# TensorE order in the image phase, table load and banks in the token phase, expert weights and result rows in other transfers

## The chip, the cores and the metric

The kernel runs on one core of a Trainium2 chip. The metric is the device time of one execution in microseconds (us). TensorE multiplies matrices from SBUF into PSUM, VectorE and ScalarE work on elements, GpSimd works on elements in SBUF and issues indirect transfers, SyncE issues transfers. In views of the trace these are PE (PEld for its weight loads, PEldq for its sequencer), DVE, ACT, POOL and SP.

## The reference, cut to what matters

```python
x = x + conv(_gn(x))                      # 16 images of 16x16 tokens, 128 channels: group norm, q/k/v, 8x8 windows,
                                          # 16 heads: softmax(q k^T + bias + mask) v, projection
t = _to_tokens(x)
t = t + attn(_ln_t(t))                    # 8 heads; 32 queries of each head chosen by top_k of a sampled score; residual,
                                          # norm, feed-forward 512, norm
t = t + moe(_ln_t(t))                     # 2 shared experts; 8 routed ones, top 2 of a softmax gate
# moe:  top_v, top_i = top_k(softmax(t @ gate_w.T + gate_b), 2)
#       routed = sum over the 2 chosen experts of top_v * (gelu(t @ rw1.T + rb1) @ rw2.T + rb2)
```

## The kernel before

All five engines run hand-written streams that meet at counted semaphores; the order of each stream is the order of its code.

**Image phase.** One step per image (`step` on each engine, a loop over images 4 to 14, the others written out) works on three images at once: the newest (`new`: query/key products `qk` in four parts f = 0 to 3, alternately into PSUM banks B and A, window scores, softmax), the one before (`mid`: transposes of its probabilities `probs_tr` in four quarters j, product with v, projection, residual and its mean and variance) and the one before that (`old`: its normalised rows `norm_apply`, transposed in `norm_tr`, and projections for the sampled score). TensorE's order in a step was: qk 0, qk 1, probs_tr (all four quarters; the last two need the second half of the probabilities, which GpSimd scales, semaphore p_ready), qk 2, qk 3, norm_tr, first half of the scores, further products. ScalarE copies PSUM out in that order and makes `norm_apply` (L714) from a scale and an offset. The scale is a power on GpSimd (`norm`, L502), the offset `ln_off` is made from it on VectorE (`norm_offset`, L1444). From image 4 on GpSimd also splits a weight matrix (`split_up`, L547) behind the power, and SyncE's loop waits for that split before it stores the split, loads the next matrix and the next image, and stores the two halves of `pack` (k and v of an earlier image, L347, and its residual and norm, L340). ScalarE (L726) and VectorE (L1464) write the next k and v into `pack` behind the first of these.

**Token phase.** `body(it)` works on image it in the attention, it-1 in the feed-forward block, it-2 in routing and the shared experts, it-3 in their last products. Of the attention: `xtop_mm` selects tokens (L1143, into bank B, which also held the attention's result, so it waits for res1, the residual that VectorE reads from B), ScalarE copies xtop (L803), `qtop_mm` (L1148, bank A), VectorE's bdq (L1622), scores, `att_exp` on ScalarE (L808, exponentials), VectorE's scaling, `patt_tr` (L1163). Between bdq and the maximum of the scores VectorE makes xf, the normalised residual (L1677, two operations). GpSimd adds biases beside it (L591 and others). `last_norm` (L829) normalises the routed image into rowb, which GpSimd scatters by slot (`send`, L611, two transfers for each of two choices) and from which `tnt_tr` transposes; it waits for nc_off, which VectorE makes behind xf, and for the sends of the image before (`sent`). ScalarE's Gelu and Exp live in different tables, so both are loaded in an iteration; a table load stands ahead of the first function that needs it.

**Expert phase.** The routed rows lie in `slot_scratch`, sorted by expert, in 40 tiles of 256 rows. Tiles are taken in four runs of ten: the tile in turn j of buffer b is number 10b + j, so the four buffers of `wbuf` belong to different places of the list. At the end of the token phase VectorE makes the plan (L1832 to L1865). For each tile: SyncE loads the rows (`slots_in`, L464, from an address that it reads into a register, L460); TensorE transposes them (`turn_rows`, L1305), ScalarE and VectorE split the transpose, TensorE makes the two halves of the hidden layer (`ups`, L914 to L916), ScalarE the Gelu (L889), TensorE the second products of the tile before (`downs`, L1330), VectorE adds the bias (L1888). GpSimd scatters the 256 result rows (`give_back`, L661, two transfers) and then loads the weights for the tile after three others (`weights`, L653), by an index that lies out of range, so that nothing is moved, where the expert in that buffer stays.

**Tail.** SyncE reads the result rows back in two transfers of 8 images, VectorE adds both choices, weighted, to the sum (L1920, 64 operations), SyncE stores image by image.

The lines that set the load of weights and its place on GpSimd:

```python
for i in range(ROT, NTILE):
    give_back(i - ROT, i % ROT)      # waits for yb, two indirect transfers
    weights(i, i % ROT)              # waits for yb and acts of tile i - ROT
```

## Time and profile before

| | |
|---|---|
| median of 3 runs | 962.66 us (956.3 to 964.41) |
| the profiled execution | 961.09 us, span 959.2 us |
| PE busy | 743.7 us (78% of the span) |
| DVE, ACT, POOL busy | 561.5, 433.2, 447.3 us |
| mean granted TensorE clock | 0.927 |

The span runs from the first to the last instruction. Busy times are means over stages with different limits; a stage is read from its timeline (what started when) and from the chain of work that ended last, which is followed back from the last instruction through whatever released each one. A row of the timeline has a start, a duration, the engine, the line of the kernel, the operation and, in brackets, how long the engine had been idle and what ended that.

### The profile page before, as it was taken

The numbers are of one execution on the slowest core, as the hardware profiler recorded it, in microseconds if no ns is written. First come the engines' busy times: TensorE is split into PE (matmuls) and PEld (weight loads), VectorE is DVE, ScalarE is ACT, GpSimd is POOL, SyncE is SP. The second block draws the span as 40 slices with busy tenths as digits, with TensorE's granted clock in tenths as the row PEclk, the third lists the DMA queues.
The fourth block names the chain that finished last, engine by engine and source line by source line (L and its number), as shares of the span: only waits on it lengthen the run. The fifth ranks groups of instructions, "written<-read, shape, count | busy, mean of one in ns | idle before, by whom it ended". The sixth has DMA issues, their size and how long they took to land.

```text
span 959.2 us, 24996 instructions
## 1 busy us (share of the span) xinstructions
PE 743.7 (78%) x8884; PEld 673.0 (70%) x8884; DVE 561.5 (59%) x1837; ACT 433.2 (45%) x925; POOL 447.3 (47%) x465
## 2 busy tenths in 40 slices
PE   0689988889888883678888888888878488989860
PEld 0578777777777772457887787887777388979750
DVE  1677777787787754247767667767665132222217
ACT  1344455544555531125554556554544254555420
POOL 0444556555556530123455533455433276776750
PEclk9898999999999996579999999999989798999985
DMA  9735366554466543211111111111100533232336
GB/s 284 143 55 115 62 134 128 132 143 107 107 138 124 130 82 129 58 39 46 54 56 50 51 54 44 55 55 50 49 13 14 184 103 117 71 96 85 97 108 239
DMA packets 89594, 91.13 MB, mean 95 GB/s; under 512 B 13613, under 2 KB 73777, under 8 KB 89553
## 3 DMA queue, kind: packets, MB, share of 16 engines
q1 hardware_dynamic: 44112, 53.75, 17.9%
q10 hardware_dynamic: 35072, 18.11, 12.3%
q0 software_dynamic: 10368, 18.74, 5.9%
q8 instruction: 25, 0.41, 0.2%
q14 instruction: 17, 0.13, 0.1%
HBM read 71.51 MB, written 47.29 MB: 124 GB/s over the span
## 4 chain that ended last, share of the span: by engine, by line
issue 26%; PE 24%; POOL 18%; DVE 18%; ACT 6%; DMA 6%; POOLq 1%; DVEq 1%; SPq 0%; ACTq 0%
POOL probs_sp L530 4%; POOL back_scratch L661 3%; POOL slot_scratch L611 3%; POOL probs_sp L534 3%; PE psum L914 3%; PE psum L1330 2%; PE psum L915 2%; PE psum L916 2%; DMA wbuf<-expert_scratch,w_cur 2%; PE psum L1143 2%; DVE gsum L1417 2%; ACT L808 2%; DVE acc_all L1920 2%; POOL wbuf L653 2%; PE psum L1132 1%
## 5 line engine op out<-in xcount | busy, mean ns | idle before, releaser
L611 POOL DMA_INDIRECT slot_scratch<-rowb,slot_i x64 | 68.2, 1066 | 167.5 <-DVE slot_i L1757 154.7
L530 POOL TENSOR_TENSOR probs_sp<-probs_sp,gmax 128x1024 f32<-128x1024 f32 x32 | 60.9, 1902 | 115.0 <-DVE gmax L1412 115.0
L661 POOL DMA_INDIRECT back_scratch<-ybuf,dest x80 | 79.2, 991 | 51.1 <-DVE ybuf L1888 27.5
L889 ACT ACTIVATE probs_sp<-psum,wbuf 128x256 f32<-128x256 f32 x160 | 66.7, 471 | 70.7 <-PE psum L916 70.6
L1330 PE MATMUL psum<-wbuf,probs_sp 128*128 128x128 f32 x640 | 79.1, 278 | 0.0
L1330 PEld LDWEIGHTS psum<-wbuf,probs_sp 128*128 128x128 f32 x640 | 76.0, 195 | 0.0
L1869 DVE TENSOR_TENSOR xt_lo<-psum,xt_hi 128x256 fp32r<-128x256 f32 x40 | 17.0, 424 | 98.5 <-ACT xt_hi L884 98.5
L534 POOL TENSOR_TENSOR probs_sp<-probs_sp,grec 128x1024 f32<-128x1024 f32 x32 | 60.9, 1903 | 28.0 <-DVE grec L1419 28.0
L1132 PE MATMUL psum<-ew,probs_sp 128*128 128x128 f32 x512 | 68.6, 280 | 0.1
L1132 PEld LDWEIGHTS psum<-ew,probs_sp 128*128 128x128 f32 x512 | 65.4, 196 | 1.8 <-ACT probs_sp L789 0.5
L914 PE MATMUL psum<-xt_hi,wbuf 128*128 128x256 f32 x160 | 50.7, 317 | 19.5 <-DMA wbuf<-expert_scratch,w_cur 17.3
L1404 DVE TENSOR_TENSOR probs_sp<-psum,bias 128x512 f32<-128x512 f32 x64 | 41.1, 684 | 41.5 <-PE psum L961 41.5
L699 ACT ACTIVATE probs_sp<-probs_sp 128x1024 f32<-128x1024 f32 x32 | 33.8, 1057 | 52.0 <-POOL probs_sp L530 52.0
L789 ACT ACTIVATE probs_sp<-psum,cols 128x256 f32<-128x256 f32 x128 | 50.3, 474 | 10.7 <-PE psum L916 10.6
L914 PE MATMUL psum<-xn_hi,wqk_hi 128*128 128x256 f32 x128 | 40.6, 317 | 13.7 <-DVE xn_lo L1394 13.7
L914 PEld LDWEIGHTS psum<-xt_hi,wbuf 128*128 128x128 f32 x160 | 31.7, 198 | 24.9 <-issue 20.2
L653 POOL DMA_INDIRECT wbuf<-expert_scratch,w_cur x40 | 41.7, 1043 | 12.2 <-issue 12.2
L916 PE MATMUL psum<-xt_hi,wbuf 128*128 128x256 f32 x160 | 46.9, 293 | 0.0
L915 PE MATMUL psum<-xt_lo,wbuf 128*128 128x256 f32 x160 | 46.8, 293 | 0.0
L982 PE MATMUL psum<-const,probs_sp 128*128 128x128 f32 x256 | 34.0, 278 | 12.4 <-POOL probs_sp L534 12.4
L982 PEld LDWEIGHTS psum<-const,probs_sp 128*128 128x128 f32 x256 | 28.6, 142 | 15.7 <-issue 12.5
L1412 DVE TENSOR_REDUCE gmax<-probs_sp 128x16 f32<-128x1024 f32 x32 | 38.9, 1216 | 0.6
(271 smaller groups left out, 2272.0 us busy)
## 6 DMA issues: line engine op xcount, KB each, us to landing
slot_scratch<-pad ACTq DMA_DIRECT2D x16, 1105.0 KB, 9.5
keep_scratch<-pack SPq DMA_DIRECT2D x32, 256.0 KB, 2.6
xall<-keep_scratch SPq DMA_DIRECT2D x64, 128.0 KB, 2.2
expert_scratch<-wbuf SPq DMA_DIRECT2D x11, 512.0 KB, 2.9
xbuf<-slot_scratch SPq DMA_DIRECT2D x40, 130.0 KB, 2.2
xall<-rank_scratch SPq DMA_DIRECT2D x64, 64.0 KB, 1.9
up_raw<-in_up SPq DMA_DIRECT2D x11, 256.0 KB, 3.2
expert_scratch<-in_ew SPq DMA_DIRECT2D x10, 256.0 KB
```

The source lines that it names most:

```text
L530: inc(pool.tensor_tensor(half_probs(hj), half_probs(hj), per_row(gmax, hj), ALU.subtract), "p_sub")
L534: inc(pool.tensor_tensor(half_probs(hj), half_probs(hj), per_row(grec, hj), ALU.mult), "p_ready")
L611: pool.indirect_dma_start(d_rows_of[:, :], bass.IndirectOffsetOnAxis(ap=slot_i[:, k, t:t + 1], axis=0), rowb[:, t, :], None, bounds_check= ...
L653: pool.indirect_dma_start(wbuf[:, b, :], None, d_tab[0:NE * P, :], bass.IndirectOffsetOnAxis(ap=w_cur[:, b:b + 1], axis=0), bounds_check=N ...
L661: pool.indirect_dma_start(d_back[:, :], bass.IndirectOffsetOnAxis(ap=dest[:, b, s:s + 1], axis=0), ybuf[:, b, s, :], None, bounds_check=IM ...
L889: ins = act.activation(acts_of[b][:, c, :], psum[:, hh, (c % 2) * SPAN:(c % 2 + 1) * SPAN], ACT.Gelu, bias=wbuf[:, b, W_B1 + c:W_B1 + c + 1])
L914: pe.matmul(dst, w_hi, x_hi, start=True, stop=False)
L915: pe.matmul(dst, w_hi, x_lo, start=False, stop=False)
L916: return pe.matmul(dst, w_lo, x_hi, start=False, stop=True)
L982: ins = pe.transpose(psum[:, j, across(b)], prob[:, j, across(b)], ident)
L1132: ins = pe.matmul(psum[:, 2, across(t)], hid[:, k, c, across(t)], ew2[:, k, c, :], start=(k == 0 and c == 0), stop=(k == 1 and c == FCH - 1))
L1330: ins = pe.matmul(psum[:, 2 + b, across(s)], acts_of[b][:, c, across(s)], wbuf[:, b, W_UP + c * DIM:W_UP + (c + 1) * DIM], start=(c == 0), ...
```

## The change

1. *Image phase.* `probs_tr` is cut in two: TensorE's order is qk 0, qk 1, quarters 0 and 1, qk 2, quarters 2 and 3, qk 3. ScalarE copies in that order. `ln_off` is made on GpSimd behind the power, from a negated mean (`ln_neg`) that VectorE makes ahead of the variance.
2. *Token phase.* `xtop_mm` goes to bank A and waits for `cdiff` of the image before; `qtop_mm` goes to bank B and waits for res1. ScalarE runs an Exp on one column (`one_exp`) behind the copy of xtop. `last_norm` writes a buffer of its own (`rown`), and a later copy (`rows_out`) puts it into rowb; the sends wait for that copy.
3. *Experts.* SyncE loads the four first experts' weights, then, in a loop of 8 events from a table that VectorE makes, the weights of each change of expert when the buffer's old tile is written; TensorE reads from a table how many of these it needs (`need_of`) and waits for that count. GpSimd only scatters result rows. The loads of rows are issued by ScalarE.
4. *Tail.* Result rows come back in four transfers of 4 images, two from each of SyncE and ScalarE; ScalarE scales the second choice; VectorE adds the first, weighted, and then the scaled second in one operation for 4 images; four stores.

```diff
 def norm(im):
     pool.wait_ge(S["ln_ve"], im + 1)
     power(ln_rstd[:, :], ln_ve[:, :], "ln_rstd")
+    pool.wait_ge(S["ln_rstd"], 2 * im + 1)
+    inc(pool.tensor_tensor(ln_off[:, :], ln_neg[:, :], ln_rstd[:, :], ALU.mult), "ln_rstd")
...
 def norm_apply(im):
-    act.wait_ge(S["ln_c"], 5 * im + 5)
+    act.wait_ge(S["ln_rstd"], 2 * im + 2)
...
     if mid:
-        probs_tr(im - 1)
+        probs_tr(im - 1, 0)
     if new:
         qk(im, 2)
+    if mid:
+        probs_tr(im - 1, 1)
+    if new:
         qk(im, 3)
...
 def xtop_mm(im):
-    after(pe, "res1", im)
+    after(pe, "cdiff", im)
...
-        ins = pe.matmul(B[:, 0:TOK], kv[:, 0, across(t)], hot[:, t, :], start=(t == 0), stop=(t == 1))
+        ins = pe.matmul(A[:, 0:TOK], kv[:, 0, across(t)], hot[:, t, :], start=(t == 0), stop=(t == 1))
...
 def qtop_mm(im):
     pe.wait_ge(S["xtop"], im + 1)
-    inc(pe.matmul(A[:, 0:TOK], attw[:, 0, :], xtop[:, 0:TOK], start=True, stop=True), "qtop_mm")
+    after(pe, "res1", im)
+    inc(pe.matmul(B[:, 0:TOK], attw[:, 0, :], xtop[:, 0:TOK], start=True, stop=True), "qtop_mm")
...
     if attend:
         xtop_out(a)
+    if attend:
+        act.activation(one_exp[:, :], one_exp[:, :], ACT.Exp, scale=0.0)
...
+with sp.Fori(0, CHANGES) as n:
+    done = sp.value_load(event_of[0:1, 0, one(n)], min_val=1, max_val=NTILE)
+    home = sp.value_load(event_of[0:1, 1, one(n)], min_val=0, max_val=(ROT - 1) * W_ROW)
+    at = sp.value_load(event_of[0:1, 2, one(n)], min_val=0, max_val=NE * P - P)
+    sp.wait_ge(S["yb"], done)
+    sp.wait_ge(S["w_new"], 16 * n + 1)
+    sp.dma_start(wbuf[:, :, :].rearrange("p b f -> p (b f)")[:, bass.ds(home, W_ROW)],
+                 d_tab[bass.ds(at, P), :]).then_inc(S["w_new"], 16)
...
-for i in range(ROT, NTILE):
-    give_back(i - ROT, i % ROT)
-    weights(i, i % ROT)
-for i in range(NTILE - ROT, NTILE):
+for i in range(NTILE):
     give_back(i, i % ROT)
...
 if hh == 0:
-    pe.wait_ge(S[f"wg{b}"], 16 * j + 16)
+    if isinstance(j, int) and j == 0:
+        pe.wait_ge(S[f"wg{b}"], 16)
+    else:
+        needed = pe.value_load(need_of[0:1, one((j - 1) * ROT + b)], min_val=1,
+                               max_val=16 * CHANGES + 1)
+        pe.wait_ge(S["w_new"], needed)
...
 with act.Fori(0, RUN - 1) as j:
     for b in range(ROT):
         tile(j * ROT + b, b)
+        slots_in(j + 1, b)
...
+def mixed(n):
+    dve.wait_ge(S[f"xg{n}"], 16 * RUN + 16)
...
+    all4 = acc_all[:, n * BACK:(n + 1) * BACK, :].rearrange("p i (t c) -> p (i t) c", t=TILES)
+    inc(dve.tensor_tensor(all4, all4, back_of(n).rearrange("p i (t k c) -> p (i t) k c", t=TILES, k=PICKS)
+                          [:, :, 1, :], ALU.add), "mixed")
```

TensorE's stream in the loop of the image phase, before. L982 are transposes of probabilities (4 for each quarter), L914 to L916 the three products that make one 256-column block of qk, L1024 the transposes of norm_tr.

```order
L982 MATMUL psum<-const,probs_sp 128x128 [waits p_ready]
L982 MATMUL psum<-const,probs_sp 128x128 x7
L976 REGISTER_ALU
L315 REGISTER_ALU [waits p_ready]
L982 MATMUL psum<-const,probs_sp 128x128 [waits score]
L982 MATMUL psum<-const,probs_sp 128x128 x3
L982 MATMUL psum<-const,probs_sp 128x128 [waits x1_done]
L982 MATMUL psum<-const,probs_sp 128x128 x3
L940 ISA
L914 MATMUL psum<-xn_hi,wqk_hi 128x256 [waits qk_sb]
```

And of the change, the same place (L1021 are the transposes, L953 to L955 the products).

```order
L1021 MATMUL psum<-const,probs_sp 128x128 [waits p_ready]
L1021 MATMUL psum<-const,probs_sp 128x128 x7
L979 ISA
L953 MATMUL psum<-xn_hi,wqk_hi 128x256 [waits qk_sb]
L954 MATMUL psum<-xn_lo,wqk_hi 128x256
L955 MATMUL psum<-xn_hi,wqk_lo 128x256
...
L1015 REGISTER_ALU
L335 REGISTER_ALU [waits p_ready]
L1021 MATMUL psum<-const,probs_sp 128x128 [waits score]
L1021 MATMUL psum<-const,probs_sp 128x128 x3
```

The six products of qk 2 now stand between the two waits for p_ready; those of qk 3 still follow the last quarter.

ScalarE's stream in the loop of the token phase, before, from the copy of xtop to the exponentials.

```order
L803 ACTIVATE xtop<-psum 128x256 [waits xtop_mm]
L825 ISA
L315 REGISTER_ALU [waits nc]
L829 ACTIVATE rowb<-x,nc_off,nc_rs 128x128 [waits tnt_mm,sent]
L829 ACTIVATE rowb<-x,nc_off,nc_rs 128x128
L833 REGISTER_ALU
L834 ACTIVATE tnt<-psum 128x256 [waits tnt_mm]
L822 ACTIVATE xft_hi<-psum 128x256 [waits xft_mm]
L808 ACT_TABLE_LOAD
L808 ACTIVATE xall,ssum<-psum,nmax 128x256 [waits nmax]
```

And of the change, the same place.

```order
L805 ACTIVATE xtop<-psum 128x256 [waits xtop_mm]
L856 ACT_TABLE_LOAD
L856 ACTIVATE one_exp<-one_exp 128x1
L827 ISA
L335 REGISTER_ALU [waits tnt_mm,nc]
L831 ACTIVATE rown<-x,nc_off,nc_rs 128x128 [waits tn]
L831 ACTIVATE rown<-x,nc_off,nc_rs 128x128
L840 REGISTER_ALU
L841 ACTIVATE tnt<-psum 128x256 [waits tnt_mm]
L824 ACTIVATE xft_hi<-psum 128x256 [waits xft_mm]
L810 ACTIVATE xall,ssum<-psum,nmax 128x256 [waits nmax]
```

The table load went from the exponentials to a place ahead of last_norm, and the wait for `sent` left that line.

TensorE's stream between two tiles of the expert phase, in the change (L1378 is downs, L953 the first product of ups).

```order
L1378 MATMUL psum<-wbuf,probs_sp 128x128 [waits acts]
L1378 MATMUL psum<-wbuf,probs_sp 128x128 x7
L1358 ISA
L1358 TENSOR_LOAD need_of
L1358 ISA x2
L1361 REGISTER_ALU [waits w_new]
L1363 ISA [waits turn_lo]
L953 MATMUL psum<-xt_hi,wbuf 128x256 [waits acts]
```

The read of `need_of` into a register and the wait for `w_new` stand where the wait for the buffer's own load (`wg0` to `wg3`) stood.

## Rows read from the trace of the kernel before

**Rows 1.** The page, chain that ended last: share of the span by engine.
```profile
issue 26%; PE 24%; POOL 18%; DVE 18%; ACT 6%; DMA 6%; POOLq 1%; DVEq 1%; SPq 0%; ACTq 0%
```

**Rows 2.** Timeline, image phase: start us, duration us, engine, line, operation, count, [idle before].
```profile
252.94 1.16 PE L961 MATMUL psum<-heads_sp 32*64 32x64 f32 x64
...
269.48 0.70 POOL L502 TENSOR_TENSOR ln_rstd<-ln_ve,const 128x2 f32<-128x2 f32 x1 [0.57 <-DVE ln_ve L1439]
270.14 1.29 POOL L547 TENSOR_TENSOR wbuf<-up_raw,wbuf 128x512 fp32r<-128x512 f32 x1
270.16 0.60 ACT L704 ACTIVATE probs_sp<-psum 128x512 f32<-128x512 f32 x1 [1.28 <-PE psum L982]
270.21 1.24 DVE L1444 SCALAR_TENSOR_TENSOR ln_off<-ln_mv,ln_rstd 128x2 f32<-128x2 f32 x1 [0.81 <-POOL ln_rstd L502]
271.48 0.88 ACT L714 ACTIVATE pack<-pack,ln_off,ln_rstd 128x128 f32<-128x128 f32 x2
273.22 1.16 PE L961 MATMUL psum<-heads_sp 32*64 32x64 f32 x64
```

**Rows 3.** Timeline, one iteration of the token phase, same columns.
```profile
569.64 0.48 DVE L1622 SCALAR_TENSOR_TENSOR xall<-psum,cols,const 128x256 f32<-128x256 f32 x1 [0.72 <-PE psum L1148]
569.88 0.73 POOL L591 TENSOR_TENSOR x1b<-xall,rows 128x256 f32<-128x256 f32 x1
570.04 0.98 DVE L1677 SCALAR_TENSOR_TENSOR wqk<-wqk,na_rs,rows 128x128 f32<-128x128 f32 x2
573.35 1.28 ACT L808 ACT_TABLE_LOAD   x1
576.57 0.66 PE L1163 MATMUL psum<-const,xall 128*128 128x128 f32 x4 [0.95 <-DVE xall L1636]
```

**Rows 4.** Groups by line: count, busy us, mean ns, idle before.
```profile
L808 ACT ACT_TABLE_LOAD x13 | 16.7, 1283 | 0.2
```

**Rows 5.** Chain in order of time, expert phase: start us, duration us, what.
```profile
767.36 1.79 PE psum L1330 x16
770.79 1.79 PE psum L1330 x16
...
842.37 1.05 POOL wbuf L653
846.32 1.05 POOL wbuf L653
858.15 5.34 DMA wbuf<-expert_scratch,w_cur
...
922.64 3.58 PE psum L1330 x32
```

**Rows 6.** Timeline, image phase: the store of pack and two writers of pack.
```profile
253.50 0.36 SPq L347 DMA_DIRECT2D keep_scratch<-pack  x1
256.12 0.47 ACT L726 ACTIVATE pack<-psum,cols 128x256 f32<-128x256 f32 x1 [0.23 <-DMA keep_scratch<-pack]
257.12 0.41 DVE L1464 TENSOR_TENSOR pack<-psum,rows 128x256 f32<-128x256 f32 x1
```

**Rows 7.** Chain in order of time, start of the experts and tail.
```profile
748.52 7.30 DMA xbuf<-slot_scratch
...
940.14 16.63 DVE acc_all L1920 x63
```

**Rows 8.** Stretches: A:B, length, busy us of PE, PEld, DVE, ACT, POOL, granted clock, DMA.
```profile
767.00:781.00 14.00, 13.93 (x120) 13.59 (x119) 7.14 (x28) 8.77 (x21) 10.91 (x11) 1.00 0.24 64
793.40:796.40 3.00, 3.00 (x20) 3.00 (x19) 0.65 (x3) 1.11 (x3) 1.00 (x1) 0.64 0.47 120
```

**Rows 9.** Sequencer instructions of two lines: count, duration ns min/median/max, first and last start.
```profile
L460 SPq TENSOR_LOAD <-row_idx x40: 263/270/503, 747.5 to 902.9; - x40
...
L1352 PEldq MOVE  x1: 29/29/29, 785.3 to 785.3; - x1
```

**Rows 10.** Timeline of PE at the end of the first pass of the loop.
```profile
785.47 1.95 PE L1330 MATMUL psum<-wbuf,probs_sp 128*128 128x128 f32 x16
```

More of the change, by code:

```diff
@@ L488, in _ @@
+            all_back(sp)
+            for n in range(0, IMGS // BACK, 2):
+                load_back(sp, n)
+            for n in range(IMGS // BACK):
+                sp.wait_ge(S["mixed"], n + 1)
+                sp.dma_start(out.rearrange("i p t -> p i t")[:, n * BACK:(n + 1) * BACK, :],
+                             acc_all[:, n * BACK:(n + 1) * BACK, :]).then_inc(S["stored"], 16)
+            sp.wait_ge(S["stored"], 16 * (IMGS // BACK))
         @block.gpsimd
@@ L862, in body @@
                 if mix:
+                    rows_out(x)
                     gelu(x, 0, 0)
@@ L899, in _ @@
             gate_exp()
+            act.wait_ge(S["setup"], 30)
+            act.wait_ge(S["sent"], 16 * PICKS * TILES * IMGS)
+            act.wait_ge(S["filled"], 16 * IMGS)
+            for b in range(ROT):
+                slots_in(0, b, held=False)
             turn_out(0, 0)
@@ L970, in v_proj, with probs_tr @@
                 inc(product((A, B)[t], xv_hi[:, across(t)], xv_lo[:, across(t)], wv_hi[:, :], wv_lo[:, :]), "v_mm")
-            def probs_tr(im):
-                for j in range(HGRP):
+            def probs_tr(im, half):
+                for j in (2 * half, 2 * half + 1):
                     if j % 2 == 0:
@@ L1551, in _ @@
             inc(ins, "setup")
-            inc(dve.tensor_scalar(w_part[:, :], part_f[:, :], float(P), None, ALU.add), "setup")
+            for j in range(RUN - 1):
+                ins = dve.tensor_scalar(w_home[:, j * ROT:(j + 1) * ROT], free_f[:, 0:ROT], float(W_ROW), None, ALU.mult)
+            inc(ins, "setup")
             for s in range(PER):
@@ L1865, in _ @@
                                   own_at[:, :].unsqueeze(1).broadcast_to([P, NTILE, PER]), ALU.add), "setup")
+            inc(dve.tensor_tensor_scan(w_need[:, :], w_new[:, :], pk_zero[:, 0:NTILE - ROT], 0.0, ALU.add, ALU.add),
+                "setup")
+            inc(dve.memset(nothing[:, :], 0.0), "w_new")
+            changed = [P, CHANGES, NTILE - ROT]
+            which = past[:, :, :].rearrange("p a b -> p (a b)")[:, 0:CHANGES * (NTILE - ROT)]\
+                .rearrange("p (n k) -> p n k", n=CHANGES)
@@ new lines, in _ @@
+            value = past_j[:, :, :].rearrange("p a b -> p (a b)")[:, 0:CHANGES * (NTILE - ROT)]\
+                .rearrange("p (n k) -> p n k", n=CHANGES)
+            dve.wait_ge(S["setup"], 30)
+            dve.tensor_scalar(need_of[:, :], w_need[0:1, :], 16.0, 1.0, ALU.mult, ALU.add)
+            inc(dve.tensor_tensor(which, w_need[:, :].unsqueeze(1).broadcast_to(changed),
+                                  free_f[:, 1:CHANGES + 1].unsqueeze(2).broadcast_to(changed), ALU.is_equal), "setup")
```

203 lines of the change are left out of this document (112 added, 91 removed).

## The prediction, made before the changed kernel was run

> **What bounds the kernel now.** I read the chain of work that ended last first: no engine holds more than 26% of it, and the biggest share is "issue" [rows 1]. So the time is made of hand-overs, and each stage has to be read alone. The timeline gives four of them: 16 images in the image phase (about 24 to 371 us), 16 in the token phase (380 to 745), 40 expert tiles (756 to 926), and a tail.
>
> *Image phase.* Two successive score blocks of TensorE start at 252.94 and 273.22 [rows 2]: 20.28 us for one image. What holds the second one back is read from the same rows. GpSimd's power (L502) ends at 270.18, VectorE's tiny ln_off (L1444, 2 columns) then takes 1.24 us, because GpSimd's L547 runs from 270.14 to 271.43 beside it; ScalarE's norm_apply (L714) starts at 271.48, 0.03 us after it ends, TensorE's transposes of its result (norm_tr) come after, and the scores behind them.
>
> *Token phase.* The reader is to see a chain through the attention: the query product waited for the residual, so VectorE stood 0.72 us before L1622; the two xf operations (L1677) last 0.98 us beside GpSimd's L591; the Exp table is loaded (1.28 us) just before the exponentials; and TensorE stands 0.95 us before the transposes L1163 that use them [rows 3]. That load occurs 13 times at that line [rows 4].
>
> *Expert phase.* Where TensorE has all it wants, one tile follows the other every 3.43 us (767.36 to 770.79); where GpSimd is last, every 3.95 us (842.37 to 846.32) [rows 5]. GpSimd issues three indirect transfers for each tile, two for result rows and one for weights.
>
> **The change part by part.** The sum is made against the profiled execution, 961.1 us (span 959.2), which lies 1.6 us below the median of the three runs shown.
>
> *1. Image phase.* ln_off moves to GpSimd behind the power; VectorE only makes the negated mean, before the variance that starts the power (about 0.1 us). A GpSimd multiplication of two columns is not in the trace: below nothing isn't possible, above lies the power itself, 0.70 us [rows 2]; I take 0.35, since the power does more for each element. Then ScalarE may start at 270.18 + 0.1 + 0.1 + 0.35 = 270.73, 0.75 us sooner. It can use that only because the order changes with it: with TensorE doing query/key part 2 while it waits for the second half of the probabilities, and part 3 after the second transposes, ScalarE's queue has its third copy of the transposes in front of norm_apply, and that ends at 270.75 too (it is released by the same transposes as before). So 0.73 us for an image, and VectorE, which follows the scores without idling, passes it on. It is not all kept. GpSimd's L547 comes 0.5 us later now, behind the multiplication, and SyncE's queue waits for it before it stores the pack (253.50). ScalarE already waited 0.23 us for that store at 256.12, and VectorE writes the same pack at 257.12 [rows 6]. Later by 0.5 the store lands at about 256.6; VectorE, 0.73 sooner, wants it at 256.4. It loses some 0.27. By the code, 11 loop steps split a weight and 3 more have all three images in flight without it: 11 x 0.46 + 3 x 0.73 = **7 us**. With a multiplication of 0.70 it is 2, with one of nearly nothing 10.
>
> *2. Token phase.* The dummy Exp puts the table load behind ScalarE's copy of xtop, where it waits for nc_off. The copy comes before the product that L1622 (569.64) waits for, nc_off after xf's end at 571.02: there are at least 1.38 us for it, and more once that product moves up; it is covered. Its 1.28 us don't all count: TensorE's wait of 0.95 us before L1163 is all that is taken from the path, then TensorE itself is last [rows 3]. The exchange of banks lets the selection product start behind the previous image's cdiff, not behind res1, so VectorE's 0.72 us before L1622 go [rows 3]. What becomes of it depends on xf: GpSimd's L591 holds until 570.61, and xf, which used to end at 571.02, may still be kept until about 570.8 (gain 0.2) or slip in before it (gain 0.7). I take 0.5 in the middle. TensorE's gate and feed-forward work starts that much sooner, so the two add: 0.95 + 0.5 = 1.45 us in 13 iterations, 18.9, and about 0.7 us in each of the two before them (banks alone), 1.4: **20 us**. Ends: 13 x 0.95 + 13 x 0.2 = 15, and 13 x 1.67 + 2 = 24. rown and rows_out add one copy on ScalarE (0.88 us at most, as L714's two [rows 2]) ahead of the Gelu table load. The sends that wait for it also wait for slots that VectorE makes behind the next products, so it is hidden; without that cover it costs its own length.
>
> *3. Start of the experts.* The first four weight loads leave from SyncE's queue as soon as the plan exists, not behind GpSimd's sends, 1 to 2 us sooner; the first row load took 7.30 us among them [rows 7]. Gain between nothing and half of that, about 4, taken **1.5**, the middle of the earlier issue. The new tables on VectorE, a dozen operations of at most 288 columns, lie in the time in which it waits for that load.
>
> *4. Expert tiles.* From 770.79 to 922.64 are 36 tiles: 151.85 us, 4.22 each [rows 5]. GpSimd keeps two issues of the three, 3.95 x 2/3 = 2.6 us, under TensorE's 3.43. 36 x 3.43 = 123.5. To add: a weight load takes 5.34 us with GpSimd's issue in it [rows 5]; it now starts when the old tile is written (0.5 us after its products) and has two tiles, 6.86 us, so one alone is hidden; loads that wait for each other can cost 0 to 3, taken 1. Loop heads, 9 x 0.25, 2.3. That makes 126.8: **25 us**. The number of bytes loaded is no part of it: the code before already skips an unchanged expert's rows by an index out of range; what goes is the issue.
>
> Two things are added on queues that matter. ScalarE now issues the row loads: a register read (0.27 us at the median, 0.50 at most, on SyncE [rows 9]) and an issue. It is busy 8.77 of 14.00 us in a stretch of four tiles [rows 8], so 1.3 us a tile are free. TensorE reads a register for each of 36 tiles. Is that on the path? Its queue reached the loop's first register move at 785.3, while the 16 products queued before it ran from 785.47 to 787.42 [rows 9, 10]; so its sequencer is at least 2 us ahead of its array, and a read of 0.27 to 0.50 us is hidden. I take 0; exposed, it is 36 x 0.50 = 18 us at most by these rows.
>
> A page speaks against this step. The Trainium skill, DMA: Bandwidth & Descriptors, section Latency and other measured facts, gives a tensor_load a floor of about 600 ns. If that were exposed on each tile, the estimate from it would be 36 x 0.6 = 22 us and the total 928. By the same skill, TensorE: Matmul & The Clock Gate, first table, TensorE's queue is 64 deep; 16 products with their 16 weight loads fit into it, and the total stays what it is. The row on the move at 785.3 agrees with the second.
>
> *5. Tail.* VectorE's 64 operations took 16.63 us, 0.26 each [rows 7]. Half go to ScalarE, which has 32 scalings beside them (two of a like form, L714, took 0.88 us [rows 2], so 14 us). VectorE keeps 32 x 0.26 = 8.3 and gets four additions of 1024 columns, each between 0 and 2.1 (the eight that it replaces), taken 1.2; with a wait of about 0.3 each, 14.3. Gain 2.3. The last store is four times as large: 0 to 2 us more, taken 1. **1.3 us**, from -1 to 3. The reads of the result rows are shared by two queues now, which I leave at nothing.
>
> Sum: 7 + 20 + 1.5 + 25 + 1.3 = 54.8; 961.1 - 54.8 = **906 us**.
>
> **Rivals.** (A) *TensorE's register read is exposed*: the tile beat becomes 3.43 + 0.27 to 0.50, so the expert part loses 10 to 18 and the total is 916 to 924. For it: nothing like it stands in TensorE's stream before. Against it: [rows 9, 10]. (B) *The hand-overs only move*: in the image phase the pack's store takes all of the gain (it already was waited for), in the token phase xf and TensorE do; then 2 + 13 x 0.5 = 8 us instead of 27, and 925. For it: each of these waits has a next one within 0.3 us. (C) *More*: the multiplication is short, xf slips in, the first rows land 4 us sooner, the tail gives 3: 961.1 - (10 + 24 + 4 + 26 + 3) = 894. (D) *Slower than before*: the register read empties TensorE for long enough in every tile that the granted clock falls. The trace has such a place: after the wait of the load at 785.46, the granted clock of 793.4 to 796.4 was 0.64 of full speed, partly at 1.2 GHz [rows 8]. At that clock a tile takes 3.43 / 0.64 = 5.36 us, 36 x 1.93 = 69 more than forecast, 975. It turns the sign from 55 / 36 = 1.5 us a tile. Against it: a gap of 3 us did that, not one of half a microsecond. (E) *It doesn't do what it says*: the load of a tile is empty already where the expert stays, so no byte is saved; if another queue, the row loads on ScalarE, now sets the same 3.95 us, part 4 is worth only 36 x (4.22 - 3.95) = 10 us, total 921.
>
> **How the numbers follow.** Forecast 0.58 (898 to 914 by its own bounds); A 0.13; B 0.09; E 0.07; C 0.10; D 0.03. The likeliest gives 906. To leave out no more than 2 in 10 the range reaches from 893 to 925, which takes in A, most of C and E, and B's edge. About 1% is what a measurement of this kernel tells from no change: faster 0.95, within 1% 0.02, slower 0.03.
>
> **What would show it.** Image phase: score blocks 19.5 to 19.9 us apart, norm_apply right behind the third copy, and a wait of VectorE for the pack's store. Token phase: a period near 19.1, the Exp load in ScalarE's idle time before last_norm, no wait of TensorE before the transposes. Experts: 3.4 to 3.6 us a tile and no gap of TensorE before the first product of a tile; a gap of 0.3 us or more there is rival A, a granted clock below 1 behind it D. Tail: VectorE's additions waiting for ScalarE. I am wrong if the tile beat stays at 3.9, or if either phase keeps its period.

## The result, and the profile after

The changed kernel took 923.54 us (median of 4 executions, 919.2 to 935.98) against 961.64 us before (4, 956.3 to 964.41): ratio 0.9595, 95% interval 0.9532 to 0.9658. The execution of 935.98 us, whose mean granted clock was 0.887 against 0.906 to 0.912 in the others, is left out of the ratio. The forecast was 906 us with a range of 893 to 925: the sign and the range held, but 38 us came of the 55 that the sum had. The profiled execution took 924.3 us (span 922.4). By stage:

| us | before | after | difference | forecast |
|---|---|---|---|---|
| to the last power of the image phase | 361.9 | 359.6 | -2.4 | -7 |
| from there to the last scatter of token rows | 383.3 | 373.6 | -9.7 | -20 |
| from there to the first tile's xt_lo (VectorE, split of its rows) | 11.95 | 14.47 | +2.5 | -1.5 |
| from the first tile to the fourth | 10.66 | 12.12 | +1.5 | 0 |
| the other 36 | 152.07 | 125.82 | -26.3 | -25 |
| from the last to the end | 39.28 | 36.86 | -2.4 | -1.3 |

The page after, TensorE's busy time and the chain by engine, which answers to [rows 1]:

```profile
PE 745.1 (81%) x8884; PEld 683.2 (74%) x8885; DVE 553.0 (60%) x1794; ACT 449.8 (49%) x990; POOL 407.7 (44%) x442
...
PE 34%; issue 20%; POOL 19%; DVE 16%; DMA 5%; ACT 3%; POOLq 1%; SPq 0%; DVEq 0%; ACTq 0%
```

TensorE's part of the chain rose from 24% to 34%, and its busy time from 743.7 to 745.1 us, though it has the same products and fewer waits. Why shows in stretches of one iteration of the token phase each, from one first scatter to the next (columns as in [rows 8]; the granted clock is the third number from the end):

```profile
469.48:488.43 18.95, 16.93 (x132) 15.93 (x132) 14.54 (x60) 11.79 (x28) 9.29 (x11) 1.00 0.20 56
570.78:591.35 20.57, 18.55 (x133) 17.57 (x132) 14.54 (x60) 11.90 (x28) 9.30 (x11) 0.92 0.17 51
```

Before, the same stretch was:

```profile
540.60:561.12 20.52, 17.37 (x133) 16.07 (x132) 14.14 (x60) 11.27 (x26) 9.30 (x12) 1.00 0.17 51
```

So the change made an iteration 1.57 us shorter (forecast: 1.45), and from 488 us on, in ten iterations of 13, 1.62 us went again: every engine but TensorE and its weight loads (PEld) is busy as long as in the short one, within 0.11 us. Half microseconds inside the longer iteration:

```profile
580.30:580.80 0.50, 0.00 (x0) 0.00 (x0) 0.50 (x3) 0.17 (x1) 0.28 (x1) 1.00 0.00 0
581.80:582.30 0.50, 0.50 (x3) 0.50 (x4) 0.00 (x0) 0.00 (x0) 0.00 (x0) 0.50 0.82 262
584.30:584.80 0.50, 0.50 (x5) 0.50 (x4) 0.48 (x2) 0.09 (x1) 0.00 (x0) 0.50 0.00 0
585.30:585.80 0.50, 0.50 (x7) 0.50 (x6) 0.47 (x3) 0.00 (x0) 0.00 (x0) 1.00 0.00 0
```

From 581.6 to 585.0 the granted clock was 0.50 (1.2 GHz). What TensorE did ahead of it, and what the fall costs, stands in its timeline:

```profile
577.44 1.05 PE L1174 MATMUL psum<-ew,probs_sp 128*128 128x128 f32 x8
579.02 1.13 PE L1197 MATMUL psum<-xall 128*128 128x256 f32 x4 [0.53 <-DVE xall L1665]
581.64 0.69 PE L1265 MATMUL psum<-const,rown 128*128 128x128 f32 x2 [1.49 <-ACT rown L831]
...
582.55 1.91 PE L1174 MATMUL psum<-ew,probs_sp 128*128 128x128 f32 x8
```

Two waits, 0.53 and 1.49 us, with 1.13 us of products between them; then eight products that took 1.05 us before the waits take 1.91. Before the change TensorE's waits were 1.38, 0.84 and 0.95 us, spread over the iteration. But the short iterations up to 488 us have the same two waits at the same place and keep full speed, as this row of the short one shows. So the waits alone don't decide it.

```profile
480.34 0.43 PE L1265 MATMUL psum<-const,rown 128*128 128x128 f32 x2 [1.49 <-ACT rown L831]
```

The image phase, GpSimd's powers, the new ln_off, ScalarE's third copy of the transposes (L704), norm_apply and VectorE's wait for the store of pack, which answer to [rows 2, 6]:

```profile
246.79 0.70 POOL L516 TENSOR_TENSOR ln_rstd<-ln_ve,const 128x2 f32<-128x2 f32 x1 [0.63 <-DVE ln_ve L1488]
247.57 0.20 POOL L554 TENSOR_TENSOR ln_off<-ln_neg,ln_rstd 128x2 f32<-128x2 f32 x1
247.41 0.60 ACT L704 ACTIVATE probs_sp<-psum 128x512 f32<-128x512 f32 x1 [0.69 <-PE psum L1021]
247.91 0.87 ACT L714 ACTIVATE pack<-pack,ln_off,ln_rstd 128x128 f32<-128x128 f32 x2
254.25 0.42 DVE L1507 TENSOR_TENSOR pack<-psum,rows 128x256 f32<-128x256 f32 x1 [0.35 <-DMA keep_scratch<-pack]
266.69 0.70 POOL L516 TENSOR_TENSOR ln_rstd<-ln_ve,const 128x2 f32<-128x2 f32 x1 [0.63 <-DVE ln_ve L1488]
287.61 0.70 POOL L516 TENSOR_TENSOR ln_rstd<-ln_ve,const 128x2 f32<-128x2 f32 x1 [0.63 <-DVE ln_ve L1488]
```

The multiplication took 0.20 us. norm_apply starts 0.14 us behind it, as the third copy ends. One step is 19.90 us, the next 20.92: from 185 us on every second one lost a microsecond at a granted clock of 0.92 (1.5 us at 0.84 in the last). The kernel before had two such steps too, 21.76 and 21.77 us at 0.84 and 0.92 against its usual 20.28.

The start of the experts, the last scatter, the four weight loads, the row loads and TensorE's first transposes, after:

```profile
733.12 1.14 POOL L628 DMA_INDIRECT slot_scratch<-rowb,slot_i  x1 [0.30 <-issue]
733.36 3.75 SPq L480 DMA_DIRECT2D wbuf<-expert_scratch  x4
739.80 3.55 ACTq L910 DMA_DIRECT2D xbuf<-slot_scratch  x4
746.40 0.66 PE L1348 MATMUL psum<-const,xbuf 128*128 128x128 f32 x2 [13.95 <-DMA xbuf<-slot_scratch]
```

13.28 us from the scatter to the transposes, against 10.76 before. The scatter itself landed after 5.71 us, against 2.28 before. The chain over the expert tiles, which answers to [rows 5]:

```profile
762.68 1.79 PE psum L1378 x16
766.12 1.79 PE psum L1378 x16
...
888.29 3.58 PE psum L1378 x32
```

From 762.68 to 888.29 are 36 tiles: 3.49 us each, against 4.22 before and 3.52 forecast. In the tail, which answers to [rows 7]:

```profile
905.22 4.78 ACT L942 ACTIVATE xall<-xall,cw_all 128x128 f32<-128x128 f32 x16 [16.04 <-DMA xall<-back_scratch]
905.27 2.19 DVE L1991 SCALAR_TENSOR_TENSOR acc_all<-xall,cw_all,acc_all 128x128 f32<-128x128 f32 x8 [12.95 <-DMA xall<-back_scratch]
907.77 1.23 DVE L1998 TENSOR_TENSOR acc_all<-acc_all,xall 128x1024 f32<-128x1024 f32 x1 [0.31 <-ACT xall L942]
...
917.85 1.22 DVE L1998 TENSOR_TENSOR acc_all<-acc_all,heads_sp 128x1024 f32<-128x1024 f32 x1
```

A wait of 0.3 us is left for the first addition alone, and an addition takes 1.23 us (forecast: 1.2).

### The profile page after: what moved, and what is told of

Its sections match the earlier page's. It is cut to its first block, busy times and chain, and to the rows that moved or that the text cites. A ratio compares the mean times of both kernels' runs of the same rounds, so it can differ in the third digit from the quotient of the medians.

```text
span 922.4 us, 25229 instructions
## 1 busy us (share of the span) xinstructions
PE 745.1 (81%) x8884; PEld 683.2 (74%) x8885; DVE 553.0 (60%) x1794; ACT 449.8 (49%) x990; POOL 407.7 (44%) x442
## 4 chain that ended last, share of the span: by engine, by line
PE 34%; issue 20%; POOL 19%; DVE 16%; DMA 5%; ACT 3%; POOLq 1%; SPq 0%; DVEq 0%; ACTq 0%
PE psum L1378 7%; POOL slot_scratch L628 5%; PE psum L953 5%; POOL probs_sp L544 5%; PE psum L954 4%; PE psum L955 4%; POOL probs_sp L548 3%; PE psum L1174 3%; DVE wqk L1720 2%; DVE gsum L1465 2%; DMA wbuf<-expert_scratch 1%; DMA samp_i<-in_samp 1%; POOL nc_rs L516 1%; ACT rown L831 1%; DVE probs_sp L1452 1%
## 5 line engine op out<-in xcount | busy, mean ns | idle before, releaser
L1378 PE MATMUL psum<-wbuf,probs_sp 128*128 128x128 f32 x640 | 77.9, 275 | 0.0
L1174 PE MATMUL psum<-ew,probs_sp 128*128 128x128 f32 x512 | 77.2, 302 | 0.1
L1174 PEld LDWEIGHTS psum<-ew,probs_sp 128*128 128x128 f32 x512 | 73.9, 218 | 1.9 <-ACT probs_sp L791 0.5
L1378 PEld LDWEIGHTS psum<-wbuf,probs_sp 128*128 128x128 f32 x640 | 74.7, 192 | 0.0
L953 PE MATMUL psum<-xn_hi,wqk_hi 128*128 128x256 f32 x128 | 41.5, 324 | 14.5 <-DVE xn_lo L1442 14.5
L953 PE MATMUL psum<-xt_hi,wbuf 128*128 128x256 f32 x160 | 49.7, 311 | 3.3 <-issue 1.2
L955 PE MATMUL psum<-xt_hi,wbuf 128*128 128x256 f32 x160 | 46.1, 288 | 0.0
L1000 PE MATMUL psum<-heads_sp 32*64 32x64 f32 x2048 | 39.1, 227 | 2.3 <-ACT heads_sp L688 1.4
L953 PE MATMUL psum<-tnt_hi,up_hi 128*128 128x256 f32 x128 | 39.9, 312 | 0.2 <-ACT probs_sp L799 0.2
L1465 DVE TENSOR_REDUCE gsum<-probs_sp 128x16 f32<-128x1024 f32 x32 | 38.7, 1208 | 0.9 <-ACT probs_sp L699 0.9
L1000 PEld LDWEIGHTS psum<-heads_sp 32*64 32x64 f32 x2048 | 34.7, 140 | 5.7 <-issue 2.3
```

Of the source, the lines that this page charges most:

```text
L953: pe.matmul(dst, w_hi, x_hi, start=True, stop=False)
L955: return pe.matmul(dst, w_lo, x_hi, start=False, stop=True)
L1000: ins = pe.matmul(psum[ww * WTOK:(ww + 1) * WTOK, j, col:col + WTOK], qt[r, c, at], kt[r, c, at], start=True, stop=True, tile_position=(j ...
L1174: ins = pe.matmul(psum[:, 2, across(t)], hid[:, k, c, across(t)], ew2[:, k, c, :], start=(k == 0 and c == 0), stop=(k == 1 and c == FCH - 1))
L1378: ins = pe.matmul(psum[:, 2 + b, across(s)], acts_of[b][:, c, across(s)], wbuf[:, b, W_UP + c * DIM:W_UP + (c + 1) * DIM], start=(c == 0), ...
L1465: inc(dve.tensor_reduce(gsum[:, at], half_probs(hj), AX.X, ALU.add), "grec")
```

## Experiments

**Does the clock hold the token phase back?** TensorE's longest wait filled with products that nobody uses:

```diff
+                if attend and mix:
+                    idle_products(B[:, 256:384], 11)    # 11 transposes of the identity
                 if mix:
                     tnt_tr(x)
```

> The changed kernel with 11 extra transposes of a constant (128x128, about 0.11 us each, their result is read by nobody) on TensorE in each full iteration of the token phase, behind the attention's score products, where it idled 1.49 us before the transposes of rown. Theory 1 (clock): the iterations of 20.57 us are those in which TensorE, after two idle pieces of 0.53 and 1.49 us, was granted 1.2 GHz for some 3.4 us; with the second piece filled the clock stays at full speed, every iteration takes 18.95 us, the phase gets some 11 x 1.6 = 17.6 us shorter: about 906 us. Theory 2 (another chain holds the period at 20.5 and the lower clock only used its slack): granted clock near 1.00, period still about 20.5, total about 923 us. Theory 3 (the extra products get in the way of the real ones): period above 20.6, total above 925 us.

Measured: 905.36, 905.69, 919.88 and 927.02 us, at mean granted clocks of 0.927, 0.929, 0.907 and 0.890. In the profiled one (905.36) the 13 iterations of the loop take 18.94 to 19.02 us at full clock:

```profile
580.01:598.97 18.96, 18.14 (x143) 17.22 (x143) 14.55 (x60) 11.79 (x28) 9.30 (x12) 1.00 0.17 55
```

Theory 1 holds there: no instruction that counts was moved, and the 1.6 us of each iteration are gone. It doesn't say where the other two executions lost their time, since they weren't profiled.

**And the image phase?** 15 such transposes in each full step, ahead of the first qk, of norm_tr and of the v products.

```diff
+                if new and mid and old:
+                    idle_products(C[:, 384:512], 3)     # and 6 ahead of norm_tr, 6 ahead of v_proj(im, 0)
                 if new:
                     qk(im, 0)
```

> The changed kernel with 15 extra transposes of a constant (their result is read by nobody) in each full step of the image phase, in TensorE's three waits: 3 before the first query/key products, 6 before the transposes of norm_apply's result, 6 before the v products. Theory 1 (clock): the steps of 20.9 us among those of 19.85 us are those with a granted clock of 0.92; with the waits filled they go, four falls in the loop at about 1.05 us: total about 919 us, all steps 19.85 us. Theory 2 (the falls do not come from these waits): steps of 20.9 us remain, total about 923 us. Theory 3 (the extra products delay the real ones): all steps longer than 19.9 us, total 925 us or more.

Measured: 916.81 us (4 executions, 914.64 to 918.98), ratio 0.9556 (0.9503 to 0.9609). In its profile the steps of the loop are 19.8 to 20.0 us; from the first power of the phase to its last are 288.0 us, against 295.2 in the change. The token phase kept its falls. Theory 1 holds by the steps; the total alone does not part from the change's 0.9595 (0.9532 to 0.9658).

**Do order and ln_off belong together?**

```diff
                 if mid:
                     probs_tr(im - 1, 0)
-                if new:
-                    qk(im, 2)
                 if mid:
                     probs_tr(im - 1, 1)
                 if new:
+                    qk(im, 2)
                     qk(im, 3)
```

(and in ScalarE's copies accordingly)

> The changed kernel with only the order of the image phase undone: TensorE again does all four quarters of the transposes of probabilities and then query/key parts 2 and 3, ScalarE copies in that order; ln_off stays on GpSimd. Theory 1 (the prediction: the two belong together, since ScalarE's third copy of transposes ends when norm_apply may start): undisturbed steps near the old 20.28 us, at best 20.1. Theory 2 (moving ln_off alone gave the gain): undisturbed steps of 19.85 us as with the change.

Measured: 922.2 us; an undisturbed step:

```profile
248.36:268.51 20.15, 17.60 (x353) 15.41 (x352) 14.66 (x34) 10.35 (x19) 11.57 (x11) 1.00 0.55 129
```

Theory 1: ln_off alone is worth 0.13 us (20.28 to 20.15), the order on top of it 0.34 (to 19.81), together 0.47. The order without ln_off was not run.

**What made the start longer?**

```diff
             sp.wait_ge(S["setup"], 30)
+            sp.wait_ge(S["sent"], 16 * PICKS * TILES * IMGS)
             for b in range(ROT):
```

> The changed kernel with the first four weight loads (834 KB each) held back on SyncE until all scatters of rows have landed, as the row loads on ScalarE are. Theory 1 (contention: the early weight loads hold up the landing of the last scatter, for which ScalarE's row loads wait): from the start of the last scatter to TensorE's first transposes 13.3 us become about 10.8 as in the kernel before, total some 2.5 us less. Theory 2 (the delay comes from the new tables on VectorE or the register reads on ScalarE): still about 13.3 us. Theory 3 (the weights, now later, are last): 13.3 us or more, and TensorE waits for them before its first products.

Measured: 922.46 us. The same four rows as above:

```profile
738.61 1.14 POOL L629 DMA_INDIRECT slot_scratch<-rowb,slot_i  x1 [0.30 <-issue]
742.03 3.62 ACTq L911 DMA_DIRECT2D xbuf<-slot_scratch  x4
742.12 3.73 SPq L481 DMA_DIRECT2D wbuf<-expert_scratch  x4
746.41 0.66 PE L1349 MATMUL psum<-const,xbuf 128*128 128x128 f32 x2 [8.47 <-DMA xbuf<-slot_scratch]
```

7.80 us instead of 13.28: Theory 1, and more than it forecast. The scatter lands after 2.44 us instead of 5.71, the row loads leave 3.42 us after it instead of 6.68, and land in 4.25 us instead of 6.46. First to fourth tile took 10.49 us instead of 12.12. Of these 7 us only 1.6 are left in the span: 2.3 us went in the image phase (one step of 23.60 us at a granted clock of 0.64) and 2.9 between it and the first scatter (granted clock 0.64 instead of 0.69), stages that the edit doesn't touch.

The 1.6 us of the first three tiles are not shown to be the weights' doing. In the change the second tile ran at a granted clock of 0.56, before and with late weights at 1.00; the same three tiles took 12.82 us in another run below that holds the weights back (real work) and 10.63 in one that doesn't (no early table load).

**All three together**, which is also the best version found.

> The changed kernel with three edits together: the 11 extra transposes of a constant in TensorE's wait of the token phase, the 15 in the three waits of the image phase (their results are read by nobody), and the first four weight loads of the experts held back until all scatters have landed. Theory (all three losses are separate: falls of the clock in the token phase, falls in the image phase, contention at the start): 923.5 - 17 - 5 - 7 = about 894 us, token iterations 18.95 us, image steps 19.85 us, 7.8 us from the last scatter to TensorE's first transposes. Rival (the clock falls somewhere else instead, so that filling one wait only moves the fall): 905 us or more, with iterations or steps at a granted clock of 0.92 left in the loops.

Measured: 892.39 us (5 executions, 890.28 to 892.88), ratio 0.9284 (0.9255 to 0.9313), as the theory had it (894). Both loops run undisturbed, and the start takes 7.51 us (709.19 to 716.70):

```profile
241.84:261.68 19.84, 19.24 (x368) 17.01 (x367) 14.75 (x34) 10.35 (x19) 11.58 (x12) 1.00 0.58 130
574.52:593.48 18.96, 18.12 (x143) 17.19 (x143) 14.56 (x60) 11.78 (x28) 9.32 (x11) 1.00 0.19 56
```

**The two parts of the token term.** The early table load taken out, and in another kernel the banks put back:

```diff
-                if attend:
-                    act.activation(one_exp[:, :], one_exp[:, :], ACT.Exp, scale=0.0)
```

> The changed kernel without the early exponential on one column, so that the Exp table is loaded just before the attention's exponentials again; banks as changed. Read from the iterations at full clock. Theory 1 (the prediction's term): 0.95 us of the load stand on the path, iterations of 18.95 + 0.95 = about 19.9 us. Theory 2 (the load is hidden either way now): 18.95 us. Theory 3 (its whole length is on the path): 18.95 + 1.28 = 20.2 us.

Measured: 926.19 us; undisturbed iterations of 20.29 to 20.33 us (four of 13 had a fall, and took 20.68 to 21.45):

```profile
511.53:531.82 20.29, 17.31 (x132) 15.96 (x132) 14.53 (x60) 11.59 (x27) 9.28 (x11) 1.00 0.19 51
```

Theory 3: an iteration is 1.34 us longer, the load's 1.28 us and 0.06. Against the short iteration of the change TensorE is idle for 2.98 us instead of 2.02, and busy for 17.31 instead of 16.93.

```diff
-                after(pe, "cdiff", im)          # xtop_mm: A -> B, behind res1
+                after(pe, "res1", im)
-                after(pe, "res1", im)           # qtop_mm: B -> A
```

(and the banks in the products and in their readers accordingly)

> The changed kernel with the exchange of banks undone: the selection product waits for the residual's read of bank B again; early table load as changed. Read from the iterations at full clock. Theory 1 (the prediction's middle): the exchange was worth 0.5 us, iterations of about 19.45 us. Theory 2 (its lower end, VectorE's xf operations kept it to 0.2): 19.15 us. Theory 3 (VectorE's whole wait of 0.72 us came back): 19.7 us.

Measured: 917.21 us; iterations of 19.18 us, Theory 2:

```profile
570.51:589.69 19.18, 16.94 (x133) 15.95 (x132) 14.12 (x60) 11.80 (x28) 9.26 (x12) 1.00 0.18 56
```

So the exchange was worth 0.23 us, the lower end. Where VectorE's other half microsecond went is in the rows of the change (xf is now L1720):

```profile
477.19 0.47 DVE L1665 SCALAR_TENSOR_TENSOR xall<-psum,cols,const 128x256 f32<-128x256 f32 x1
477.54 0.72 POOL L635 TENSOR_TENSOR wqk<-xall,bo 128x256 f32<-128x256 f32 x1
477.65 1.49 DVE L1720 SCALAR_TENSOR_TENSOR wqk<-wqk,na_rs,rows 128x128 f32<-128x128 f32 x2
478.22 0.77 POOL L607 TENSOR_TENSOR x1b<-xall,rows 128x256 f32<-128x256 f32 x1
```

xf takes 1.49 us beside two operations of GpSimd instead of 0.98 beside one; with the old banks it takes 0.96 again. The Trainium skill, SBUF — State Buffer, section SBUF: two separate sides, has it that a VectorE operation with two inputs in SBUF and a GpSimd operation that reads SBUF lock each other out for the whole instruction; the trace agrees: the two operations of the pair end at 478.41 and 479.14 us, each 0.15 us behind the end of one of GpSimd's, and take 0.51 us more. No iteration of the loop fell in clock here, and the total was below that of the change although each undisturbed iteration is longer. Timed:

> The changed kernel with the exchange of banks undone, as in the earlier look, now timed. Theory 1 (iterations of 19.18 us leave TensorE's waits where the clock does not fall, those of 18.95 us do not): in every execution the token phase stays free of the falls, total 913 to 919 us, below the 923.5 us of the change, though each undisturbed iteration is 0.23 us longer. Theory 2 (the falls lock in by chance in some executions, whatever the banks): times spread from 916 to 930 us.

Measured: 911.16, 911.29, 920.3 and 921.37 us (median 915.8), ratio 0.9534 (0.9455 to 0.9613), which does not part from the change's interval. The profiled execution (920.3) has 13 iterations of 19.14 to 19.21 us at full clock, but an image step of 23.75 us at 0.64:

```profile
284.27:308.02 23.75, 22.93 (x343) 20.65 (x342) 14.49 (x34) 8.74 (x17) 11.56 (x12) 0.64 0.49 111
```

So Theory 1 holds for the token phase as far as it was profiled, and the times spread more than it said, by falls in another phase.

**Is TensorE's register read hidden?**

```diff
-                        needed = pe.value_load(need_of[0:1, one((j - 1) * ROT + b)], min_val=1,
-                                               max_val=16 * CHANGES + 1)
+                        for _ in range(4):
+                            needed = pe.value_load(need_of[0:1, one((j - 1) * ROT + b)], min_val=1,
+                                                   max_val=16 * CHANGES + 1)
```

> The changed kernel with TensorE's register read before each expert tile done four times instead of once (the same number is read). Theory 1 (the prediction: the read is hidden because TensorE's sequencer is about 2 us ahead of its array): the reads are some 0.6 us each with what checks them, the sequencer reaches them about 1.7 us before the tile's first product is due, so one is free and four are not: 4 x 0.6 - 1.7 = 0.7 us a tile, a beat of about 4.1 us, some 25 us in all. Theory 2 (a read costs nothing at any count, as it runs beside the array): beat of 3.44 us as with one. Theory 3 (already exposed): three more cost 3 x 0.6 = 1.8 us, a beat of about 5.2 us.

Measured: 961.62 us, 36 tiles in 161.64 us: 4.49 each, 1.0 more than with one read. The granted clock is 1.00 in these tiles, so no fall is in it. A read takes 0.30 us (median; 144 of them). Theory 3 would be 5.2, Theory 2 3.44; Theory 1 has the right mechanism and was 0.4 low. So the cover is real and finite: one read fits (3.49 us a tile, and 3.43 to 3.44 where TensorE has all it wants, as before), four don't.

**Real work instead of idle products?** The kernel of all three, without the 11 transposes:

```diff
+                if late:
+                    down(y, 1, 1)
                 if mix:
                     tnt_tr(x)
                 if ffn:
                     xft_tr(f)
-                if late:
-                    down(y, 1, 1)
```

> The kernel of the run with all three edits, but without the 11 extra transposes in the token phase: in their place TensorE does the last eight products of the shared experts (0.9 us, real work that stood behind the transposes of xf) in front of the transposes of rown. Theory 1 (only TensorE's idle stretch matters to the clock): the clock stays at full speed, iterations of 18.95 us or, where the moved products come off the path, down to 18.95 - 0.9 = 18.05: total 880 to 892 us. Theory 2 (the wait only moves behind the transposes of rown, for ScalarE's copy, and the idle time lies together as before): granted clock 0.92 in the iterations, 20.5 us, total about 909 us.

Measured: 911.45 us (4 executions, 908.26 to 917.32), ratio 0.9504 (0.943 to 0.9577). Nine of 13 iterations have the fall again; undisturbed ones are no shorter:

```profile
542.32:561.27 18.95, 17.39 (x133) 16.20 (x132) 14.53 (x60) 11.78 (x28) 9.33 (x11) 1.00 0.19 55
602.11:622.56 20.45, 18.86 (x133) 17.73 (x132) 14.56 (x60) 12.00 (x28) 9.31 (x12) 0.92 0.17 52
```

Theory 2: the wait of 1.49 us became 0.60 ahead of rown, 0.26 ahead of the gate and 0.20 ahead of the feed-forward products. So 1.06 us of waits in three pieces, instead of 1.49 in one, didn't keep the clock; the 11 extra products did.

**Weights behind the first rows?** The kernel of all three, the second to fourth weight loads behind the row loads:

```diff
             for b in range(ROT):
+                if b == 1:
+                    for r in range(ROT):
+                        sp.wait_ge(S[f"xg{r}"], 16)
```

> The kernel of the run with all three edits, but of the four first weight loads only the first leaves when the scatters have landed; the other three wait until the four first row loads have landed. Theory 1 (the row loads, 4 us among the weight loads against 2.1 us at the median later, share the transfer engines with 3.3 MB of weights): TensorE's first transposes come about 1.5 us sooner, total about 891 us. Theory 2 (the second tile's weights become late): the first transposes are sooner but TensorE waits 1 us or more for the second or third tile's weights, total the same 892 us or more.

Measured: 897.85 us (4 executions, 897.39 to 899.38), ratio 0.9364 (0.9307 to 0.9421), 5.5 us above the kernel of all three. Last scatter to first xt_lo: 8.94 us, against 8.69 with all four together; to the fourth tile 11.86, against 10.75. Theory 1 falls. Of Theory 2 the second half holds: the first transposes were no sooner (7.76 us against 7.51), but TensorE waited 2.15 us for the second tile's weights. Between the two profiled executions (4.3 us of span) only 1.4 us are there; 3.7 went before the first scatter of the token phase (426.50 against 422.81 us, at a granted clock of 0.65 instead of 0.71 behind the image phase), which the edit doesn't touch, and 0.9 came back later in the token phase.

**Issue or bytes in the expert phase?** A third indirect transfer for each tile, out of range:

```diff
+                pool.indirect_dma_start(
+                    d_back[:, :], bass.IndirectOffsetOnAxis(ap=far[:, 0:1], axis=0),
+                    pad[:, 0:DIM], None, bounds_check=IMGS * TOK * PICKS - 1, oob_is_err=False)\
+                    .then_inc(S[f"back{b}"], 16)
```

> The changed kernel with a third indirect transfer on GpSimd for each expert tile again, behind the two scatters of result rows; all its indices lie out of range, so that it moves no byte (and it is counted with the two scatters where result rows are waited for). Theory 1 (the prediction: what the change took away in the expert phase is GpSimd's issue, not bytes): the beat where GpSimd is last goes from 3.44 us back to 3.95 us, 36 tiles 36 x 0.5 = some 18 us longer than the 125.8 us of the change. Theory 2 (an empty issue is free; the weight loads themselves, late or in each other's way, made the old beat): beat of 3.44 us, no change.

Measured: 939.65 us, span 15.3 above the change's. GpSimd has a beat of 3.83 us, three times 1.28, with 0.3 us between its issues:

```profile
803.02 0.98 POOL L674 DMA_INDIRECT back_scratch<-pad,far  x1 [0.30 <-issue]
804.30 0.97 POOL L670 DMA_INDIRECT back_scratch<-ybuf,dest  x1 [0.30 <-issue]
805.58 0.97 POOL L670 DMA_INDIRECT back_scratch<-ybuf,dest  x1 [0.30 <-issue]
806.86 0.97 POOL L674 DMA_INDIRECT back_scratch<-pad,far  x1 [0.30 <-issue]
```

By the beat that would be 36 x (3.83 - 3.44) = 14.0 us. Measured are 7.5 us in the tiles, where TensorE waits for GpSimd now and then, and 8.3 behind them, where GpSimd works off what is left. Theory 1, in the main: an issue that moves nothing (0.98 us) holds GpSimd as long as one that does (0.97), and the third one brings back a beat of 3.83, not all of the 3.95.

It does not bring back the 26.3 us that the tiles gained. Of the 36 tiles before, 16 came at GpSimd's beat (3.91 to 3.97 us), which makes some 8 us over 3.44. Four others took 6.95 to 8.50 us, some 17.6 over it, because TensorE waited 3.07 to 3.59 us for a load that did move weights, and then worked at a lower clock after some of them. The first of the four, in the kernel before:

```profile
785.46 1.05 POOL L653 DMA_INDIRECT wbuf<-expert_scratch,w_cur  x1 [0.30 <-issue]
791.01 0.38 PE L914 MATMUL psum<-xt_hi,wbuf 128*128 128x256 f32 x1 [3.59 <-DMA wbuf<-expert_scratch,w_cur]
```

The load landed 5.34 us after its issue, and GpSimd had issued one transfer after another, 0.3 us apart, since 767.04. In the change, where SyncE loads the weights, one such wait of 0.93 us is left in the tiles. That the old loads were late because they stood behind the scatters in GpSimd's queue is read from these rows; no run puts them back there.

## Why the prediction was right or wrong

*Image phase: 7 forecast, 2.4 measured.* The working for one step came out: 0.47 us (20.28 to 19.81) for 0.46, with the order needed for it. The third copy, which the prediction put level with ln_off, ended last, so the multiplication's 0.20 us instead of 0.35 gained nothing; VectorE's wait for pack's store was 0.18 to 0.38 us in undisturbed steps for the 0.27 forecast. So the 10 us that the prediction gave for a multiplication of nearly nothing were not to be had. What failed is that the step was multiplied with its count as if TensorE's clock stayed at full speed: four steps lost 1.0 to 1.5 us. With the waits filled the phase is another 7 us shorter, from its first power to its last 10.6 less than before; some 3 of these are falls that the kernel before had itself.

*Token phase: 20 forecast, 9.7 measured.* An iteration gained 1.57 us where 1.45 were forecast, but the parts were mis-sized: the table load 1.34 instead of 0.95, because TensorE's idle time, which the prediction took for all that the load put on the path, did fall by 0.96, but its busy time fell by 0.38 as well (why, no run shows); the banks 0.23 instead of 0.5, since xf was kept by GpSimd, which the prediction had as its lower end. That the sum of the two came out at 1.57 is luck: 0.39 too little in one part, 0.27 too much in the other. The miss is the clock: 10 x 1.62 = 16 us.

*The step that failed* is therefore the same in both, the count of steps and iterations at full clock, and the cause stands in the list of rivals: a falling clock was priced only for the expert tiles (D), with a chance of 0.03, though the row that showed one [rows 8] concerns TensorE in any stage. The parts 1 and 2 took waits out of TensorE's stream and asked what was late next, but not what the clock would do when the waits that are left stand elsewhere. 923.5 lies where A (916 to 924) and B (925) were put, and is neither: the beat of the tiles was right, and the hand-overs did bring their gain. That it lies inside the stated range is luck in this sense: the range was made for A, B, C and E.

*Start: 1.5 us less forecast, 2.5 more measured*, the wrong sign. "The first four weight loads leave sooner" was true (0.24 us after the last scatter's issue began). The prediction priced what they gain, not what they are in front of: the landing of the scatter (5.71 us, and 2.44 with the weights held back), for which the row loads wait, and the rows themselves. The first three tiles lost 1.5 us more, at a lower granted clock; that this comes from the weights is not shown.

*Expert tiles: 126.8 forecast, 125.6 measured.* The new beat is TensorE's own, and the read of the register is hidden (so not rival A), as the run with four reads shows. "What goes is the issue" is only a part of the account: of what went, some 8 us are the third issue's beat and some 17.6 are the four late loads of weights, which the prediction didn't name. The sum held because it was built from the new beat alone. The Trainium skill's floor of about 600 ns for a tensor_load (DMA: Bandwidth & Descriptors, section Latency and other measured facts) does not fit the 0.30 us here; the measurement decides. E (the row loads keep 3.95 us) fell with the beat of 3.44.

*Tail: 1.3 forecast, 2.4 measured.* The operations were sized well (1.23 against 1.2); the waits of 0.3 came once and not four times (0.9 us).

What stays open: which arrangement of waits loses the clock. The idle time alone does not tell. TensorE was idle for 3.15 us of an iteration before and for 2.23 with the old banks, without falls in the loop; for 2.98 without the early table load, with falls in 4 of 13; for 2.0 in the change, with falls and without; for 1.6 with real work in the wait, with falls in 9 of 13; and for 0.8 with the wait filled, without. Shown is only that the falls recur at the same place of the loop once they are there, and that filling the waits ended them in those loops.

## What to carry to other kernels

When a change shortens a loop in which TensorE waits, read the granted clock of single iterations, early and late ones: a fall that recurs can eat a gain that is otherwise just as computed, and a few products that nobody uses, put into the longest wait, show in the profile of one run whether it does. Before a large load is moved forward, look for the small transfer that it then stands in front of. On GpSimd count the indirect issues as well as the bytes, and look for loads that wait their turn behind them.

## What was not expected of the hardware

An edit that made each iteration 0.23 us shorter (the banks) stood beside a loss of 1.6 us in ten of them through the granted clock. TensorE kept or lost full speed with waits of the same length at the same place, depending on the iteration (469.48 and 570.78). An indirect transfer that moves no byte held GpSimd for 0.98 us and another 0.30 before the next one.
